# Attention over a 12,544-row context on one core: value sums and scores in turn by single units, maxima spread around them

### What is the reference?

```python
q = (query @ Wq + bq).reshape(B, Nq, H, D).transpose(0, 2, 1, 3)
k = (key_value @ Wk + bk).reshape(B, Nkv, H, D).transpose(0, 2, 1, 3)
v = (key_value @ Wv + bv).reshape(B, Nkv, H, D).transpose(0, 2, 1, 3)
attn = jax.nn.softmax(jnp.einsum('bhqd,bhkd->bhqk', q, k) * scale, axis=-1)
x = jnp.einsum('bhqk,bhkd->bqhd', attn, v).reshape(B, Nq, Cq)
return x @ Wo + bo
...
x = x + _L0_xattn_ref(_layernorm(x), ctx_768, ...)
x = x + _L0_attn_ref(_layernorm(x), ...)      # scan
x = x + _L0_ffn_ref(_layernorm(x), ...)
x = x + _L1_xattn_ref(_layernorm(x), ctx_768, ...)
x = x + _L1_attn_ref(_layernorm(x), ...)
x = x + _L1_ffn_ref(_layernorm(x), ...)
```

### What does the change do?

In every chunk the two pv steps of a pair are no longer back to back. The new order of a pair is `pv`, `b`, `s`, `pv`, `b`, `s`, then the remaining `b`; the run of `b` at the end has one step fewer. In the last pair of a chunk the `ot` copy comes behind the second pv, and thereby behind the exponentials of the next chunk's first unit. In the prologue the maxima come in threes between single projection steps, the row step stands behind the last projection of chunk 2, and four maxima ahead of the first score. The idle matmuls at the start of L0 go from 16 to 6. The amount of other work and the number of maxima per pair are the same.

```diff
-WARM = (16, 2)
+WARM = (6, 2)
...
-    plan += pair("v", 0, 0) + pair("v", 0, 2) + pair("k", 1, 0) + pair("k", 1, 2) + [("k1", 1, 0)] + some(4, 0)
-    plan += [("v", 1, 0), ("k1", 1, 1)] + some(2, 0) + [("v", 1, 1), ("k2", 1, 0)] + some(4, 0)
-    plan += [("v", 1, 2)] + some(2, 0) + [("v", 1, 3), ("k2", 1, 1)] + some(4, 0)
-    plan += [("k", 2, 0)] + some(2, 0) + [("k", 2, 1)] + some(4, 0)
-    plan += [("k", 2, 2)] + some(2, 0) + [("k", 2, 3)] + some(8, 0)
-    plan += pair("v", 2, 0) + [("row", 0, 0)] + pair("v", 2, 2) + some(2, 1) + score(0) + some(2, 1) + score(1)
-    plan += some(3, 1)
+    plan += pair("v", 0, 0) + pair("v", 0, 2) + pair("k", 1, 0) + pair("k", 1, 2) + [("k1", 1, 0)]
+    plan += some(3, 0) + [("v", 1, 0), ("k1", 1, 1)] + some(3, 0) + [("v", 1, 1), ("k2", 1, 0)]
+    plan += some(3, 0) + [("v", 1, 2)] + some(3, 0) + [("v", 1, 3), ("k2", 1, 1)]
+    for kind, k in (("k", 0), ("k", 2), ("v", 0)):
+        plan += some(3, 0) + [(kind, 2, k)] + some(3, 0) + [(kind, 2, k + 1)]
+    plan += some(2, 0) + pair("v", 2, 2) + [("row", 0, 0)]
+    plan += some(4, 1) + score(0) + some(1, 1) + score(1) + some(2, 1)
...
-            plan += [("pv", c, 2 * w), ("pv", c, 2 * w + 1)]
-            if w == UNITS // 2 - 1:
-                plan.append(("ot", c, 0))
+            sums = [("pv", c, 2 * w), ("pv", c, 2 * w + 1)] + [("ot", c, 0)] * (w == UNITS // 2 - 1)
+            plan += sums[:1]
...
-            plan += score(c * UNITS + 2 * w + 2) + some(1, limit) + score(c * UNITS + 2 * w + 3)
-            plan += some(n - 1 - made, limit)
+            plan += some(1, limit) + score(c * UNITS + 2 * w + 2) + sums[1:]
+            plan += some(1, limit) + score(c * UNITS + 2 * w + 3)
+            plan += some(n - 2 - made, limit)
```

### What does the profiler show before the change?

One profiled execution on the slowest core, in us unless ns is written; L12 is line 12 of the kernel. 1 busy time (PEld: TensorE's weight loads), 2 busy tenths in 40 slices (PEclk: granted clock), 3 DMA queues, 4 the chain that ended last, 5 costly groups with the idle time before them and its releaser, 6 DMA issues.

```text
span 1282.0 us, 30469 instructions
## 1 busy us (share of the span) xinstructions
PE 1140.0 (89%) x13011; PEld 735.0 (57%) x13011; DVE 712.5 (56%) x1356; ACT 704.9 (55%) x1387; POOL 202.1 (16%) x114
## 2 busy tenths in 40 slices
PE   8899999999999999716799899999999999999777
PEld 5455555565555565516696455555555555565565
DVE  3665555556556564489323676556555565565343
ACT  4476566666666666442213466666666565566422
POOL 0231221222212110000000222122222111210000
PEclk9999999999999999858999999999999999999889
DMA  9664434444434350440822854444343344350360
GB/s 205 143 152 109 110 95 116 116 100 104 103 91 105 88 171 3 145 152 1 308 79 60 186 138 105 106 116 115 89 116 92 92 116 103 84 147 2 141 213 5
DMA packets 84248, 144.92 MB, mean 113 GB/s; under 512 B 10056, under 2 KB 73936, under 8 KB 83600
## 3 DMA queue, kind: packets, MB, share of 16 engines
q1 hardware_dynamic: 83216, 142.85, 42.7%
q10 hardware_dynamic: 896, 0.12, 0.1%
HBM read 64.64 MB, written 0.15 MB: 51 GB/s over the span
## 4 chain that ended last, share of the span: by engine, by line
PE 57%; DVE 24%; ACT 10%; issue 5%; DMA 2%; SPq 2%; DVEq 0%; ACTq 0%
PE ring L583 28%; DVE mpart L1317 16%; PE st L583 13%; PE ot L583 12%; ACT work L1053 6%; SPq L406 2%; DVE arena L1456 1%; PE ring L750 1%; ACT arena L1018 1%; DMA warena<-ctxT 1%; ACT arena L1029 1%; ACT work L1059 1%; DMA arena<-rows 1%; PE ring L711 1%; DVE arena L1436 1%
## 5 line engine op out<-in xcount | busy, mean ns | idle before, releaser
L1317 DVE TENSOR_REDUCE mpart<-ring 128x1 f32<-128x448 f32 x896 | 518.8, 620 | 370.0 <-PE ring L583 364.2
L1053 ACT ACTIVATE work<-st 128x512 f32<-128x512 f32 x784 | 404.6, 606 | 100.6 <-PE st L583 99.2
L583 PE MATMUL ring<-arena,qst 96*128 96x448 bf16 x896 | 267.4, 357 | 14.9 <-DVE mpart L1317 11.1
L583 PE MATMUL ot<-work,arena 128*17 128x128 f32 x6272 | 232.1, 275 | 9.4 <-ACT work L1053 0.6
L583 PE MATMUL st<-qst,arena 97*128 97x128 bf16 x3136 | 238.2, 219 | 1.1 <-DMA qst<-rowb 1.1
L583 PEld LDWEIGHTS st<-qst,arena 97*128 97x128 bf16 x3136 | 190.8, 98 | 59.3 <-issue 41.0
L544 POOL TENSOR_TENSOR arena<-arena 128x896 f32<-128x896 f32 x52 | 98.0, 1884 | 629.5 <-ACT arena L1025 629.3
L583 PEld LDWEIGHTS ot<-work,arena 128*17 128x17 f32 x6272 | 144.6, 97 | 79.4 <-ACT work L1053 46.1
L583 PEld LDWEIGHTS ring<-arena,qst 96*128 96x128 bf16 x896 | 79.1, 98 | 140.8 <-DVE mpart L1317 88.2
L583 PE MATMUL ring<-wkv,warena 64*128 64x256 f32 (+1 forms) x640 | 130.0, 400 | 12.1 <-DVE mpart L1317 12.1
L583 PE MATMUL ring<-warena,wkv 64*128 64x448 f32 (+1 forms) x352 | 119.8, 576 | 11.9 <-DVE mpart L1317 11.9
(11 more groups left out here) (284 smaller groups left out, 767.9 us busy)
## 6 DMA issues: line engine op xcount, KB each, us to landing
arena<-arena SPq DMA_DIRECT2D x336, 224.0 KB, 3.8
arena<-ffn_W SPq DMA_DIRECT2D x16, 1024.0 KB, 13.1
warena<-ctxT SPq DMA_DIRECT2D x60, 224.0 KB, 4.6
warena<-ctxT SPq DMA_DIRECT2D x26, 448.0 KB, 4.0
arena<-f SPq DMA_DIRECT2D x2, 4096.0 KB, 26.3
arena<-scratch_bc SPq DMA_DIRECT2D x1, 2048.0 KB, 7.2
arena<-rows SPq DMA_DIRECT2D x1, 1792.0 KB, 6.9
wkv<-L_wkv SPq DMA_DIRECT2D x8, 128.0 KB, 5.7
```

What stands on the lines that cost most here:

```text
L583: return nc.tensor.matmul(o, l, r, start=start, stop=stop, **kw)
L1053: nc.scalar.activation(pbuf[:, n % 2, half * 512:(half + 1) * 512], st[:, 2 * (n % 2) + half], ACT.Exp).then_inc(*signal(f"{lay}_exp_done"))
L1317: V.reduce_max(mpart[:, 2 * h + hf:2 * h + hf + 1], ring[:, BANKS[step][0], 0:HALF], AX_X).then_inc(*signal(f"{lay}_b_max"))
```

### How fast was the old version?

| | before |
|---|---|
| median of 3 runs | 1280.26 us (1278.75 to 1282.37) |
| profiled execution | 1283.87 us, span 1282.0 us |
| PE busy | 1140.0 us, 89% |
| VectorE (DVE) busy | 712.5 us, 56% |
| ScalarE (ACT) busy | 704.9 us, 55% |
| granted TensorE clock, mean | 0.975 |
| PE busy from 100 to 200 us | 94.75 of 100 us |

### What did the forecast say?

The prediction took TensorE to bound the attention layers, busy for 95 of 100 us. From 1280 us it took 38 us for the chunks and 6 us for prologue and warm-up: 1236 us, between 1208 and 1272.

### What happened to the run time?

The kernel now needs 3.7% less time.

| | before | after |
|---|---|---|
| median | 1280.89 us (1278.75 to 1282.37, 4 runs) | 1233.39 us (1230.95 to 1236.76, 4 runs) |
| ratio to before | | 0.9632, 95% interval 0.9604 to 0.966 |
| span of the profiled execution | 1282.0 us | 1230.6 us |
| PE busy | 89% | 92% |
| PE busy, 100 to 200 us | 94.75 us | 99.08 us |

A middle chunk is read from its first value group to that of the next one: 304.62 to 340.12 us before, 291.69 to 325.60 us after.

A forecast was written before the change was run, and what follows sets the result against it.

The forecast's parts named there:

- The run of three overruns the ring; 3.0 us a chunk are lost there, and 0.6 of them stay.: End of six of a chunk's seven pairs: about 0.5 us lost each as three banks are still being reduced; 0.6 us stays.
- The 0.7 us that values wait for exponentials at a chunk's start goes.: Seventh pair of a chunk: value group takes 1.78 us against 1.07; scores between two value sums remove the 0.7 us.
- Each extra value group costs 0.25 us, or 0.6 us if the maxima behind it wait.: Seven more groups a chunk add 1.75 us; slow case 4.2 us, ending near 1305 us, chance of slower 0.12.
- Net 1.35 us a chunk, over 28 chunks 38 us.: Attention chunks: 3.1 us removed a chunk, 1.75 us added by extra value groups, taken over 28 chunks.
- Prologue and warm-up bring 6 us.: Program start and prologues: idle matmuls ending earlier give perhaps 2 us, maxima in threes some 2 us in each layer.
- 0.7 us won against 1.75 us added: Alternation in one chunk: the seventh pair's wait for exponentials goes, 0.7 us; seven more value groups cost 1.75 us.

### Why the forecast hit, and which of its steps did not

The kernel went from 1280.89 to 1233.39 us. The main cause is the spread of the maxima. TensorE writes each maximum step (scores that only serve a running maximum) into a ring of three PSUM banks, in 0.2 us; VectorE reduces them at 0.53 us a step when they stand in a row, and a bank is taken again 1.07 us after the step in it began. Before, each pair of units ended with a run of three such steps, so that the next user of the ring needed the bank of the run's first step: TensorE lost about 0.5 us there, in six of seven pairs of a chunk. With one of them moved ahead of a score group the run is two long, the bank that is needed was written before the scores, and the wait is 0.03 us. With the maxima spread and the value groups kept together, the kernel took 1225.17 us; with the value groups in turn with the scores and the maxima in their old places it took 1303.66 us, against 1281.04 us for the kernel before beside them (both had the new prologue, which alone changed nothing that could be measured). The two parts work against each other.

Point by point, with what was forecast:

- *The run of three overruns the ring; 3.0 us a chunk are lost there, and 0.6 of them stay.* Right in kind, small in size. The next user of the ring starts 0.43 us after a run of two maxima, where it was 1.07 us after three. Less the maximum that only moved (0.20 us) this is 0.44 us a pair, 2.6 us a chunk instead of 2.4.
- *The 0.7 us that values wait for exponentials at a chunk's start goes.* In part. The double value group there, 1.78 us long before, is 0.57 us for each half now, but 0.2 us came back: the copy of the finished sum is queued on ScalarE behind the next unit's exponentials, and TensorE stands 0.31 us ahead of the new chunk. With the last pair kept together the copy came in time and the exponentials were waited for instead; the kernel took 1227.45 us, mostly from fewer switches.
- *Each extra value group costs 0.25 us, or 0.6 us if the maxima behind it wait.* The first was near, the second did not come: 0.22 us. With the value groups together a pair with keys took 5.67 us, with them apart 5.90. The timeline shows where: 1.13 us for two separate groups up to the step behind each, 1.00 us for one double group, and 0.54 instead of 0.45 us from scores to values. The Trainium skill, "TensorEngine Tiling (Array Packing)", section "Key Properties", says that changing the tiling mode, and not only the tile, drains TensorE. The value matmuls use column tiles (each head has its own 32 columns of the array, `tile_position` in the kernel), the others do not, and the traces agree with it: before the change a value group starts 0.29 us after a maximum step (311.50 to 311.79 us), a score group 0.19 us after one (313.25 to 313.44 us) and an fp32 projection without column tiles 0.20 us after one (29.58 to 29.78 us). So it is not the change to fp32 that costs; that it is the tiling mode and nothing else in these matmuls was not tried apart.
- *Net 1.35 us a chunk, over 28 chunks 38 us.* Too small; the two loops gained 46.1 us. The step that failed is to take all 28 chunks as alike. Only 20 of them are middle chunks; each gained 1.59 us (35.50 to 33.91: 2.6 at the ring and 0.5 at the chunk's start, less 7 times 0.22), together 32 where the forecast has 27. The last chunk of each layer has no maxima and no projections, so every pair there waited for exponentials (2.95 us a pair). There the alternation is worth 4.2 us a layer (20.34 to 16.11 us; with the spread alone it is 20.33), 8.5 in all where the forecast has 2.7. The other six chunks and what stands ahead of the first value groups gained about 6 us, where the forecast has 8.
- *Prologue and warm-up bring 6 us.* Missed. The two traces show 3.8 us less there, but with these parts alone the kernel took 1282.19 us, ratio 0.9997 (0.9973 to 1.0021): no gain can be measured. Ending the idle matmuls 3.3 us sooner moves TensorE into waits that differ from trace to trace, 0.46 to 2.23 us for weights and 0.64 to 1.99 us for context in the five traces with this prologue. And the first scores, which now stand closer behind the row of maxima, wait 0.93 us in L0 and 1.14 us in L1 in all five, where they did not wait before.

So 1236 us came out near 1233.39 us in part by luck: too little in the loops (38 for 46) and too much in the prologue (6 for about none) nearly cancel. The trace of the kernel after also has 2.2 us less in the blocks behind L1, where the granted clock is higher (0.83 against 0.66 in the first 10 us of them, 0.96 against 0.91 in the 40 us from 21 us on); what sets it there was not tried.

The forecast also took the alternation as part of the gain. Its account of one chunk already held the answer: 0.7 us won against 1.75 us added. Taken apart, the alternation alone slows a middle chunk from 35.50 to 36.58 us, and on top of the spread from 33.27 to 33.91. In the traces 20 middle chunks at 0.64 us cost 13 us and the first chunk of each layer 1.2 us, the two last chunks give back 8.4, and the others nearly cancel: 7.0 us are left, the difference of the two spans (1230.6 and 1223.6 us). The medians, 1233.39 and 1225.17 us, differ by 8.2. The intervals of these two ratios (0.9604 to 0.966 and 0.9541 to 0.9615) just overlap; the chunk times in the traces are what tells them apart.

### What carries over to other kernels?

Count how many steps in a row use a buffer ring, and set that against its depth and the time of its reader: here a run as long as the ring, followed by one more user, stalled the writer although the reader was busy for only 56% of the time. What counts is how long before the next user the step was written whose bank it needs. When a diff makes two reorderings, price them apart, since one can pay for the other: here the maxima's places brought about 56 us (1281.04 to 1225.17) and the alternation took 8 back. And price the chunks that lack part of the work by themselves: their limit was another engine, and the reordering that cost time everywhere else paid there.

### What did the runs show of the hardware?

- A PSUM bank that TensorE wrote with 448 columns and VectorE reduced was taken again 1.07 us after the matmul began (313.89 to 314.96 us before, 299.79 to 300.87 after), though in a row such steps pass at 0.53 us each.
- Going from full-array matmuls to column-tiled fp32 ones (128x17 weights) and back cost TensorE 0.22 us for each extra value group: about 0.09 us going in (0.54 us in place of 0.45 from scores to the next step), and 0.13 us coming out (two groups of 16 take 1.13 us up to the step behind each, one of 32 takes 1.00).
- The releaser of a wait can change without the time changing much. At a chunk's start TensorE waited for a copy (0.31 us); with the copy early it waited for the exponentials that had stood behind it, and the two pairs around it gained only 0.24 us.
